# Local attention that projects its values instead of weighing tokens with joint weights

### What does this kernel compute?

```python
def attn_layer(x, Wqkv, qs, ksc, Wo):
    qkv = x @ Wqkv
    q, k, v = jnp.split(qkv, 3, -1)
    ...
    q = l2norm(q) * qs
    k = l2norm(k) * ksc
    ...
    q = q * cos * scale + rotate_half(q) * sin * scale
    inv = 1.0 / scale
    k = k * cos * inv + rotate_half(k) * sin * inv
    out = local_attention(q, k, v)
    out = out.transpose(0, 2, 1, 3).reshape(b, n, INNER)
    return out @ Wo
...
for i in range(DEPTH):
    x = attn_layer(shift_tokens(x), Wqkv[i], q_scale[i], k_scale[i], Wo[i]) + x
    x = ffn_layer(shift_tokens(x), ln_g[i], ln_b[i], W1[i], b1[i], W2[i], b2[i]) + x
return x
```

### What was edited?

The values of a tile are projected by two matmuls of 512 columns from the same tokens, each giving one head of every pair, and copied by ScalarE to `v_tok`. Windows whose keys do not already lie on the 64 partitions that the probabilities have are copied there by DMA within SBUF (`v_win`, eight transfers per tile on the queue of SyncE). Each head's values are then weighed with its probabilities, 64 small matmuls per tile, and eight matmuls per unit project out. The joint weights and the transposed token windows are gone. Query and key weights are reordered so that a bank holds one half of all sixteen heads; the sine product is then one operation of 512 elements instead of two of 256, and `ms` has one buffer instead of two. The lists of turns are reordered, and SyncE runs turns too.

```diff
+            def move_values(k, off):
...
+                s, before = off % VSLOTS, (off - 1) % VSLOTS
+                ring_emptied(sp, k, "v", off, 1)
+                for e in range(2):
+                    r = 64 * e
+                    at = [i for i in range(WT) if i != V_ALIGNED[e]]
+                    for n, i in enumerate(at):
+                        if i == 0:
+                            sp.dma_start(v_win[r:r + W, s, n, :], v_tok[P - W:P, before, e, :]).then_inc(v_moved[s], 16)
+                            sp.dma_start(v_win[r + W:r + 2 * W, s, n, :], v_tok[0:W, s, e, :]).then_inc(v_moved[s], 16)
+                        else:
+                            sp.dma_start(v_win[r:r + 2 * W, s, n, :], v_tok[W * (i - 1):W * (i + 1), s, e, :]).then_inc(v_moved[s], 16)
...
-                    bank, full = ring_take(k, ("xd", off, i))
-                    for j in range(XD_USE):
-                        c = (XD_USE * i + j) * W
-                        last = tr(bank[:, j * P:(j + 1) * P], xsa[:, c:c + P], ident)
-                    last.then_inc(full, 1)
+            def values(k, off, e0, e1):
...
+                for e in range(e0, e1):
+                    bank, full = ring_take(k, ("v", off, e))
+                    mm(bank, xsa[:, t * P:(t + 1) * P], wv[:, e * 512:(e + 1) * 512], start=True, stop=True).then_inc(full, 1)
...
-                    for i in range(2):
-                        wi = 2 * wp + i
-                        last = mm(bank[:, i * 256:(i + 1) * 256], xd[64 * e:64 * e + 64, t * WT + wi + 2 * (1 - e), :],
-                                  pT[64 * e:64 * e + 64, :, W * wi:W * wi + W], start=True, stop=True)
...
+            def weigh_values(k, off):
...
+                s = off % VSLOTS
+                pe.wait_ge(v_moved[s], (k.v + off // TILES + 1) * (V_DMAS * 16))
+                (bank0, full0), (bank1, full1) = (ring_take(k, ("o", off, 0), ("p", off, 0), ("p", off, 1)), ring_take(k, ("o", off, 1)))
+                mm(bank0[:, 0:W], identb[:, :], maskb[:, 0, 0:W], start=True, stop=True)
+                for i in range(WT):
+                    for m in range(PAIRS // 2):
+                        for c in range(2):
+                            for e, bank in ((0, bank0), (1, bank1)):
+                                rows, p = slice(64 * e, 64 * e + 64), 2 * m + c
+                                keys = v_tok[rows, s, e, :] if i == V_ALIGNED[e] else v_win[rows, s, i - (i > V_ALIGNED[e]), :]
+                                last = mm(bank[64 * c:64 * c + 64, m * P + W * i:m * P + W * (i + 1)], keys[:, p * E:(p + 1) * E],
+                                          pT[rows, p, W * i:W * (i + 1)], start=True, stop=True)
...
-                    last = mm(ps[:, 7, :], mh[:, e, p, :], yT[:, e, p, :], start=(n == 0), stop=(n == 2 * PAIRS - 1))
+                    last = mm(ps[:, 7, :], wo[:, e, m, :], av[:, e, m, :], start=(n == 0), stop=(n == PAIRS - 1))
...
-                src = ps[:, PROJ_BANK[t * 4 + n], :].rearrange("p (h e) -> p h e", e=E)
-                nc.vector.tensor_tensor(rot[:, t % 2, heads, :], src,
-                                        tab[:, 2 * s, t, :].unsqueeze(1).to_broadcast([P, 8, E]), ALU.mult)
-                wait(dve, S["join_done"], (g - 2) * 2 + s + 1 if not isinstance(g, int) or g > 1 else 0)
-                for half in range(2):
-                    o, i = half * E // 2, (1 - half) * E // 2
-                    last = nc.vector.tensor_tensor(ms[:, t % 2, heads, o:o + E // 2], src[:, :, i:i + E // 2],
-                                                   tab[:, 2 * s + 1, t, o:o + E // 2].unsqueeze(1).to_broadcast([P, 8, E // 2]),
-                                                   ALU.mult)
-                last.then_inc(S["prod_ready"], 1)
+                src = ps[:, PROJ_BANK[t * 4 + n], :].rearrange("p (h e) -> p h e", e=E // 2)
+                def table(i, o):
+                    return tab[:, 2 * s + i, t, o:o + E // 2].unsqueeze(1).to_broadcast([P, H, E // 2])
+                nc.vector.tensor_tensor(rot[:, t % 2, heads, here:here + E // 2], src, table(0, here), ALU.mult)
+                wait(dve, S["join_done"], (g - 1) * 2 + s + 1 if not isinstance(g, int) or g else 0)
+                nc.vector.tensor_tensor(ms[:, heads, there:there + E // 2], src, table(1, there), ALU.mult).then_inc(S["prod_ready"], 1)
```

More of the change, by code:

```diff
@@ L52 @@
 A_BOUT, A_BDOWN, A_END = 0, 1, 2
[L54 to L58, removed]
-RING = (
[L64 to L71, removed]
+VSLOTS = TILES
+V_ALIGNED = (1, 3)
+V_DMAS = 8
+RING = (
+    [("o", -2, i) for i in range(0, 2)] + [("t", 0, i) for i in range(0, 4)] + [("p", -1, i) for i in range(0, 2)] + [("v", 1, 0)]
+    + [("o", -1, i) for i in range(0, 2)] + [("t", 1, i) for i in range(0, 2)] + [("v", 1, 1)]
+    + [("t", 1, i) for i in range(2, 4)] + [("v", 2, 0)] + [("p", 0, 0)] + [("ln", -1, 0)] + [("t", 2, i) for i in range(0, 2)]
+    + [("v", 2, 1)] + [("p", 0, 1)] + [("v", 3, i) for i in range(0, 2)] + [("t", 2, i) for i in range(2, 4)]
+    + [("o", 0, i) for i in range(0, 2)] + [("xn", -1, 0)] + [("v", 4, 0)] + [("p", 1, i) for i in range(0, 2)]
+    + [("gate", -1, 1)] + [("val", -1, 1)] + [("gate", -1, 2)] + [("val", -1, 2)] + [("t", 3, i) for i in range(0, 4)]
+    + [("o", 1, i) for i in range(0, 2)] + [("v", 4, 1)] + [("p", 2, i) for i in range(0, 2)]
 )
@@ L76, with __init__ @@
 RING_PER = [RING_BANK.count(r) for r in range(RINGS)]
-M_BANK = ((0, 2), (1, 2))
-M_PER = [sum(pair.count(r) for pair in M_BANK) for r in range(RINGS)]
 PROJ_BANK = [i % 3 for i in range(TILES * 4 - 1)] + [1]
 PROJ_GAP = [next(d for d in range(1, 5) if PROJ_BANK[i - d] == PROJ_BANK[i]) for i in range(TILES * 4)]
-TILE_KEYS = ("t", "p", "y")
+TILE_KEYS = ("t", "p", "v", "o")
 UNITS = L * B
 class Turn:
-    def __init__(self, v, prev, here, nxt, at=None, builds=0):
-        self.v, self.units, self.at, self.builds = v, (prev, here, nxt), at, builds
+    def __init__(self, v, prev, here, nxt, at=None):
+        self.v, self.units, self.at = v, (prev, here, nxt), at
     def unit(self, off):
@@ L115, with program @@
 A_STEPS = 1 + 2 + 2
-def program(nc, x, avec, abias, wq, wdown, wup, wout, wqkv, wvt, wo, w1, w2, fvec, qks, cst, atab, ftab, out):
+def program(nc, x, avec, abias, wq, wdown, wup, wout, wqks, wvs, wos, w1, w2, fvec, qks, cst, atab, ftab, out):
     ctx = ExitStack()
@@ L259, in ring_emptied, with run_turns, layer @@
             ring_wait(eng, k, [(kind, off, part) for part in parts])
[L261 to L265, removed]
         def scores_read(eng, n):
             eng.wait_ge(S["sc_used"], min(n, UNITS * TILES) if isinstance(n, int) else n)
-        def run_turns(eng, turn, build):
-            def rest(l, attention):
+        def run_turns(eng, turn):
+            def layer(l, attention):
                 at = lambda i: i if attention else None
-                build(Turn(l * B + 1, None, None, None), l)
                 with eng.Fori(1, B - 1) as b:
-                    turn(Turn(l * B + b, (l, b - 1), (l, b), (l, b + 1), at(b - 1), l + 1))
+                    turn(Turn(l * B + b, (l, b - 1), (l, b), (l, b + 1), at(b - 1)))
                 last = isinstance(l, int) and l == L - 1
-                turn(Turn(l * B + (B - 1), (l, B - 2), (l, B - 1), None if last else (l + 1, 0), at(B - 2), l + 1))
+                turn(Turn(l * B + (B - 1), (l, B - 2), (l, B - 1), None if last else (l + 1, 0), at(B - 2)))
                 if not last:
-                    turn(Turn(l * B + B, (l, B - 1), (l + 1, 0), (l + 1, 1), at(B - 1), l + 1))
+                    turn(Turn(l * B + B, (l, B - 1), (l + 1, 0), (l + 1, 1), at(B - 1)))
             turn(Turn(-1, None, None, (0, 0)))
@@ L286, in run_turns @@
             with eng.Fori(0, B) as l:
-                rest(l, True)
+                layer(l, True)
             for l in range(B, L):
-                rest(l, False)
-            turn(Turn(UNITS, (L - 1, B - 1), None, None, None, L))
+                layer(l, False)
+            turn(Turn(UNITS, (L - 1, B - 1), None, None, None))
         assert B == TILES
@@ L305, in _, with layer_of, load_rotary, load_qk @@
             sp.dma_start(tabb[:, :, :, :], ftab).then_inc(S["tabb_loaded"], 16)
-            def load_layer(l):
-                layer = lambda a: a[bass.ds(l, 1)]
[L309 to L318, removed]
+            def layer_of(k, off, b):
+                u = k.unit(off)
+                return u[0] if u and isinstance(u[1], int) and u[1] == b else None
+            def load_rotary(l):
+                wait(sp, S["tab_ready"], l * 4)
+                sp.dma_start(qkvec[:, :, :], qks[bass.ds(l, 1)].to_broadcast([P, 4, E])).then_inc(S["qkv_loaded"], 16)
+            def load_qk(l):
+                wait(sp, S["qk_full"], l * (B * TILES * 4))
+                sp.dma_start(wqk[:, :], wqks[bass.ds(l, 1)].rearrange("l k n -> k (l n)")).then_inc(S["wqk_loaded"], 16)
+            def load_v(l):
```

(212 more changed lines are left out.)

157 lines of the change are left out of this document (79 added, 78 removed).

### What did one profiled run look like?

One profiled execution on the slowest core, in us unless ns is written; L12 is line 12 of the kernel. 1 busy time (PEld: TensorE's weight loads), 2 busy tenths in 40 slices (PEclk: granted clock), 3 DMA queues, 4 the chain that ended last, 5 costly groups with the idle time before them and its releaser, 6 DMA issues.

```text
span 1854.6 us, 51380 instructions
## 1 busy us (share of the span) xinstructions
PE 1734.3 (94%) x19280; PEld 1016.5 (55%) x19280; DVE 1556.0 (84%) x3401; ACT 1090.1 (59%) x1936; POOL 1155.3 (62%) x543
## 2 busy tenths in 40 slices
PE   3899999989999998999997999999999999999986
PEld 1555555545555554555554555555565565565552
DVE  5989999969999986999996998998797797798752
ACT  1657557555575663756655566566576576575561
POOL 2776687646766765667774676776565575565640
PEclk9899999989999998999998999999999999999998
DMA  3000001000001000000100000010000010000001
GB/s 109 2 2 1 0 1 48 2 17 2 1 0 40 9 6 13 2 0 1 47 1 18 2 1 0 5 44 1 16 2 0 1 47 2 13 2 0 1 2 46
DMA packets 22896, 23.48 MB, mean 13 GB/s; under 512 B 2064, under 2 KB 20016, under 8 KB 21936
## 3 DMA queue, kind: packets, MB, share of 16 engines
q1 hardware_dynamic: 22704, 20.89, 3.7%
HBM read 19.83 MB, written 1.05 MB: 11 GB/s over the span
## 4 chain that ended last, share of the span: by engine, by line
PE 81%; DVE 11%; issue 5%; ACT 1%; DMA 1%; POOL 1%; DVEq 0%; POOLq 0%; ACTq 0%; SPq 0%
PE banks L392 17%; PE banks L494 16%; PE banks L479 12%; PE banks L419 8%; PE banks L531 7%; PE banks L448 7%; PE banks L464 4%; PE banks L543 4%; PE banks L405 2%; PE banks L443 2%; DVE oraw L950 2%; DVE ss L987 1%; DVE negm L1010 1%; PE banks L631 1%; DVE ms L977 1%
## 5 line engine op out<-in xcount | busy, mean ns | idle before, releaser
L1198 POOL TENSOR_TENSOR rot<-rot,ny 128x1024 f32<-128x1024 f32 x192 | 365.6, 1904 | 298.2 <-DVE ny L867 291.7
L1188 POOL TENSOR_TENSOR rot<-rot,ms 128x1024 f32<-128x1024 f32 x192 | 454.3, 2366 | 56.8 <-DVE ms L977 56.8
L392 PE MATMUL banks<-wqk,xsa 128*128 128x512 f32 x768 | 406.0, 622 | 18.7 <-DMA wqk<-in_wqkv 13.0
L972 DVE TENSOR_TENSOR rot<-banks,tab 128x512 f32<-128x512 f32 x384 | 259.8, 677 | 112.6 <-ACT sq L693 98.0
L494 PE MATMUL banks<-yT,mh 128*128 128x512 f32 x768 | 348.8, 593 | 0.1
L1208 POOL TENSOR_TENSOR pn<-sm,rinv 128x1024 f32<-128x1024 f32 x96 | 182.8, 1904 | 242.3 <-DVE rinv L1024 231.5
L738 ACT ACTIVATE yT<-banks 128x512 f32<-128x512 f32 x384 | 210.2, 594 | 174.9 <-PE banks L479 173.6
L693 ACT ACTIVATE sq<-banks 128x512 f32<-128x512 f32 x384 | 229.2, 600 | 130.8 <-PE banks L392 130.8
L977 DVE TENSOR_TENSOR ms<-banks,tab 128x256 f32<-128x256 f32 x768 | 285.7, 413 | 0.0
L479 PE MATMUL banks<-pT,xd 64*128 64x256 f32 x1536 | 250.6, 409 | 4.2 <-issue 2.4
L419 PEld LDWEIGHTS banks<-consts,rot 128*128 128x128 f32 x1536 | 181.9, 142 | 112.2 <-issue 101.7
(11 more groups left out here) (105 smaller groups left out, 2134.5 us busy)
## 6 DMA issues: line engine op xcount, KB each, us to landing
wqk<-in_wqkv SPq DMA_DIRECT2D x6, 1024.0 KB, 5.0
wv_s<-in_wvt SPq DMA_DIRECT2D x6, 512.0 KB, 5.8
wo_s<-in_wo SPq DMA_DIRECT2D x6, 512.0 KB, 6.8
w_s<-in_w SPq DMA_DIRECT2D x6, 341.0 KB, 3.4
w_s<-in_w SPq DMA_DIRECT2D x6, 192.0 KB, 3.4
out<-rot SPq DMA_DIRECT2D x4, 256.0 KB, 2.8
qk_vec<-in_qks SPq DMA_DIRECT2D x6, 128.0 KB, 3.2
tab_base<-in_ftab SPq DMA_DIRECT2D x1, 512.0 KB, 3.5
```

Of the source, the lines that this page charges most:

```text
L392: mm(ps[:, PROJ_BANK[i], :], xsa[:, c:c + P], wqk[:, n * 512:(n + 1) * 512], start=True, stop=True).then_inc(S["qk_full"], 1)
L972: nc.vector.tensor_tensor(rot[:, t % 2, heads, :], src, tab[:, 2 * s, t, :].unsqueeze(1).to_broadcast([P, 8, E]), ALU.mult)
L1188: g.tensor_tensor(rot[:, off % 2, heads, :], rot[:, off % 2, heads, :], ms[:, off % 2, heads, :], ALU.add).then_inc(S["join_done"], 1)
L1198: g.tensor_tensor(rot[:, off % 2, heads, :], rot[:, off % 2, heads, :], ny[:, off % 2, heads].unsqueeze(2).to_broadcast([P, H, E]), ALU.mu ...
```

### How long did it take before?

| | before |
|---|---|
| median of three runs | 1859.17 us |
| profiled execution | 1856.36 us, span 1854.6 us |
| TensorE busy | 1734.3 us (94%) |
| VectorE busy | 1556.0 us (84%) |
| ScalarE busy | 1090.1 us (59%) |
| GpSimd busy | 1155.3 us (62%) |
| the chain that ended last | PE 81%, DVE 11%, issue 5% |
| the chain by line | L392 17%, L494 16%, L479 12%, L419 8%, L531 7%, L448 7% |
| mean granted TensorE clock | 0.978 of full |
| DMA queues | 23.48 MB, mean 13 GB/s |

### Did it help?

The edit cost 4.7% of the run time.

The kernel after takes 1948.57 us (median of 4 runs, 1945.57 to 1955.27), the kernel before 1862.12 us (4 runs); the ratio is 1.0471, with a 95% interval of 1.0448 to 1.0493. The forecast was 1808 us, within 1755 to 1875.

What follows compares the result with a forecast made beforehand. TensorE was taken to bound the kernel. Its terms netted -1.0 us per batch row and layer, times 24 -24 us, and unbuilt joint weights -27 us, for an expected 1808 us, range 1755 to 1875 us.

Steps and rivals of the forecast that it cites:

- The moves were counted as nothing: Value moves by DMA have most of a tile's time to land, so nothing was counted for them.
- one of its ways to a slower time: 768 DMA moves hold up the weighing by as much as 1.1 us on each of 96 tiles: about 1915 us.
- The step that failed: TensorE bounds the kernel, busy 73.34 of 75.14 us, so the sum goes over TensorE's work.
- projecting out: On TensorE, eight fp32 matmuls of 512 columns instead of sixteen: 6.9 us less per batch row and layer.
- projecting the values: On TensorE, eight more matmuls of 512 columns: 6.9 us more per batch row and layer.
- the transposes of the tokens: On TensorE, six groups of token transposes of 0.33 us go: 2.0 us less per batch row and layer.
- the joint weights: No longer built: 19.4 us of busy time and 7.2 us of waiting for ScalarE go, -27 us.
- The open term: New weighing on TensorE, 64 small matmuls per tile instead of 8: estimated 2.4 us per tile, 9.6 us per batch row.
- the case of 3.5 us per tile: Loads of 64 columns don't overlap as those of 32 do, so weighing takes 3.5 us per tile: about 1915 us.
- The rotary part: On VectorE one product of 512 replaces two of 256: about 0.14 us saved each, 2 us per batch row.

### Why was the prediction wrong?

**Main cause: the instructions.** The change lifts TensorE's matmuls and weight loads from 38,560 to 59,008 and its instruction packets of 16 KB from 125 to 256. Two runs price a packet. With the kernel before unchanged but for its inner loop written out for TensorE, packets rose from 125 to 164 and the time from 1864.28 to 1900.11 us: 0.92 us each. With four wide matmuls per tile in place of the new kernel's 64 small ones, TensorE time for them all but equal and every move kept, packets fell from 256 to 118 and the time from 1948.57 to 1783.37 us; without the 20 us at most of shorter matmuls that is 145 us, or 1.05 us each. By these prices the 131 packets more come to about 120 to 140 us, an estimate, and more than the whole loss of 86 us. The trace of the new kernel shows the same: 106 of its 122 longer stalls without a semaphore, 117 us in all, ended 1.2 to 1.6 us after an instruction packet had. The forecast had no term for them.

**Two ways lead to the packets.** One is more instructions: 2,460 matmuls and loads per batch row and layer instead of 1,600 (the totals over 24). The other is that the loop no longer feeds itself: in the kernel before a second pass ran 71 us without a single instruction packet, in the kernel after every turn fetches about twelve. Written out, the loop of the kernel before takes 39 packets more, so of the 131 about 39 stand for the lost second passes and 92 for the longer list. The Trainium skill, "Runtime: NRT & Kernel Launch", section "Instruction fetch mechanics", gives TensorE's instruction memory as 2,048 instructions, refilled in blocks of 256; the traces agree in that the body of 1,600 was kept and that of 2,460 was not. The same section calls the cost of a block mostly hidden and favours full unrolling; the measurement decides otherwise here, 36 us for 39 blocks.

**The moves were counted as nothing; they cost 49 us.** With the eight moves per tile left out the kernel took 1899.96 us. The forecast named moves that hold up the weighing as one of its ways to a slower time; that is not how they cost, since the stalls ahead of the scores, in the weighing and at the small matmul ahead of it stayed at 118 us with the moves and 121 us without. TensorE's wait for the next layer's value weights, which stand behind the moves in SyncE's queue, is 26 us shorter without them. Loading those weights ahead of the last moves gained nothing (1947.9 us): their wait fell by 22 us, and 15 us of waiting came up at the query and key weights. How the other 23 us divide between a lower clock (0.952 with the moves, 0.964 without) and contention was not separated.

**The step that failed.** The forecast took TensorE's busy time as the whole of its time, and fetching its instructions and the moves at nothing. Busy time did go down, by 44 us; idle time went up by 134: 105 us more under "issue" (32.5 to 137.7), 29 us more under waits for weights that a DMA brings (13.0 to 41.6), 21 us more at the transposes that wait for GpSimd (4.1 to 25.1), and 21 us less under the rest.

**TensorE's busy time came out near the forecast, in part by luck.** The forecast's changes to TensorE's matmuls add up to 43 us less, and 44 were measured. Term by term, each moment counted once: projecting out fell by 163 us (forecast 165); projecting the values took 187 (165); the transposes of the tokens saved 58 (48); the joint weights 19 (19). The open term, the new weighing, was set at 2.4 us per tile and measured 2.00 us undisturbed and 2.21 as it ran (212 us over 96 tiles), where the old weighing as it ran took 238 us and not the 205 that 2 x 1.07 us per tile make. So the weighing got 26 us shorter where the forecast had 24 longer, and the case of 3.5 us per tile did not come. The changed matmuls together took 79 us less. About 35 us came back elsewhere, nearly all of it in matmuls that the change leaves as they are: the scores, for one, went from 150 to 164 us. The lower clock fits that and was not tested by itself.

**The sum, done again from the traces:** the changed matmuls -79 us, the others +35, idle time +134 make 90 us; the two profiled executions differ by 89. The packets and the moves are not terms beside these: the runs name them as the cause of most of the idle time, and the lower clock that goes with them may be what made the other matmuls longer.

**The rotary part** saved half of what was forecast. One product of 512 took 679 ns and one of 256 took 413 ns on average, but two of these overlap: a pair took 744 ns (285.7 us over 384). So 0.065 us were saved each and not 0.14, 285.7 to 260.9 us in all. No run put it on the path.

**Taking the stalls out of one place did not help.** TensorE's list was reordered so that long matmuls stand between the runs of small ones. The idle time ahead of the scores fell from 58.8 to 7.4 us, the packets stayed at 256, and the kernel took 1943.73 us. That fits a price that goes by the number of packets, but doesn't show it: TensorE's busy time rose by 49 us in the new order, and no run tells whether the packets or the order itself did that.

### What carries over to other kernels?

Count instructions as a resource beside busy time: on TensorE, each 16 KB of instructions that has to be fetched cost about 1 us here, so a step that trades 8 wide fp32 matmuls for 64 small ones, 224 matmul and load instructions more, has to win about 0.9 us back each time by that price (an estimate). Look for stretches of a loop without instruction packets in the profile; here a change that made the body longer lost them, and so did writing the loop out. And when stalls stand under "issue" in a row of equal matmuls, see whether they end shortly after an instruction packet does: here taking instructions out gave back 165 us, and the one reordering that was tried nothing.

### What was not expected of the hardware?

- A loop's second pass fetched nothing at a body of about 1,600 TensorE instructions and everything at 2,460. Writing the loop out cost 2.0%.
- Most stalls of the new kernel that no semaphore explains, 106 of 122, ended 1.2 to 1.6 us after an instruction packet had.
- With two wide matmuls per tile in place of the 64 small ones, those two, fp32, of 512 columns, one on partitions 0 to 63 and one on 64 to 127, into two banks, took about 1.07 us together, where one on all partitions takes 0.86. The Trainium skill, "TensorE: Matmul & The Clock Gate", section "Part 3: Packing small matmuls — row/col tiling", has matmuls in different row groups run concurrently; the 1.07 us agree.
- The granted clock did not simply go with the stalls. Stretches at the lower level, 1.2 GHz, add up to 81 us in the kernel before, 132 with its loop written out, 188 in the kernel after and 113 with four wide matmuls, and the idle time under "issue" to 32, 52, 138 and 32 us. But without the moves they were 137 us at 136 us of such idle time, and with the reordered list 193 us at 60. What makes the clock fall stays open; its cost is part of what a packet cost above.
